# Attention transposes on TensorE: 64-row tile pairs instead of whole 128-row tiles, with new instruction orders

## The chip, the cores and the metric

The program runs on the 8 cores of one Trainium2 chip, without communication between them. Each core takes half of one of the four batches of 2048 tokens, so 1024 tokens, and the context and weights whole. A time is device microseconds of the slowest core for one execution; a kernel's time is the median of several.

## What is computed

The reference is one cross-attention block and a feed-forward block, all in fp32. `_layernorm` has no gain.

```python
x = x + attention(_layernorm(x), ctx_1024)   # 16 heads of 32, 512 wide, 128 context tokens
    qp = q @ w_q.T + b_q;  kp = ctx @ w_k.T + b_k;  vp = ctx @ w_v.T + b_v
    attn = softmax(einsum('bhtd,bhsd->bhts', qh, kh) * D ** -0.5)
    out = einsum('bhts,bhsd->bhtd', attn, vh) @ out_w.T + out_b
x = x + tanh(_layernorm(x) @ weight @ aux_weight1 @ aux_weight2 + bias)
```

## The kernel before

A core works on four tiles t = 0 to 3 of 256 tokens, each as two halves s of 128 rows. Every fp32 product but one is made of three passes over numbers split in a high half and a low half (type fp32r); a step that writes the high half on ScalarE (`xhi`, `qhi`, `chi`, `zhi`, `fhi`) is followed by one on VectorE that writes the low half (`xlo`, `qlo`, `clo`, `zlo`, `flo`). The three feed-forward matrices are folded into one first (W, WH).

The steps of TensorE for a tile are: XT, the transposes of the normalised input; Q.t.c, the queries of four chunks c; S.t.half, the scores of half of the heads; T, the transposes of the probabilities; X.t.half, the context; O.t.s, the output projection; Z.t.s, the transposes of the second layer norm; F.t.s, the feed-forward product (the last tile's second half in two parts). K, KT and V make keys and values once.

**Units.** The probabilities of a tile are 8 units n of 4 slots, a slot being 128 tokens by 128 keys; units 0 to 3 are half 0, 4 to 7 half 1. S.t.half (line 744) writes four units into the four score banks, 48 matmuls on 32-row tiles, one bank a head. Per unit follow the maximum on VectorE (`max`, line 553), four exponentials with their sums on ScalarE (`exp`, line 479), the reciprocal on VectorE (`rec`), the normalisation on GpSimd (`norm`, line 456), the transposes on TensorE (`T`, line 760) and a copy of the result out of its bank (`copy`, line 384) on VectorE or ScalarE. S.t.half waits for the exponentials of the four units before it (line 748), since they read the same banks. Half 0 of the tiles 1 and 2 goes another way, by 32 x 32 transposes on VectorE (`tp`) and DMAs (`move`), so T has 24 units.

**Banks.** All other steps share the banks 4 to 7. `dense_banks` (line 131) deals them out in turn in the order of TensorE's steps; a step waits, in `dense_bank` (line 681), until the step four places ahead of it has been read. For a T step that is the copy of its unit.

**Orders.** What each engine does in which order is written in the table ORDER (lines 66 to 118), one string for each engine, and the order of the loads in LOADS; every engine runs its list in that order and waits on semaphores.

## Time and profile before

| what | us |
|---|---|
| median of the runs | 152.12 |
| lowest run | 151.8 |
| the profiled execution's own time | 152.71 |
| its span, from the first to the last instruction of the slowest core | 150.9 |
| spans of the eight cores | 149.5 to 150.9 |

The profile is that of core 5, the slowest. PE is TensorE's matmuls, PEld its weight loads, DVE VectorE, ACT ScalarE, POOL GpSimd. A row of a timeline begins with the start from the span's start, in us, and the length; matmuls overlap, so how long a group holds the engine is read from its start to the start of the row behind it. In square brackets stand idle time ahead of the row and what ended it.

### The profile page before, as it was taken

What the parts mean: (1) busy time and instruction counts of PE and PEld (TensorE: products, weight loads), DVE (VectorE), ACT (ScalarE), POOL (GpSimd) and SP (SyncE); (2) the same over time, 40 slices, a digit from 0 to 9 for tenths busy, and PEclk for the clock granted to TensorE, in tenths of its full rate; (3) what the DMA queues carried; (4) which work ended last, traced back from release to release, by engine and by line L of the source; (5) the groups of instructions that cost most, each with busy time, mean ns of one, the idle gap of its engine ahead of it and who ended that gap; (6) DMA issues with size and microseconds to landing.
All of it is one profiled execution on the core that took longest, in us unless ns stands there. A gap on an engine that the chain in (4) does not pass through costs nothing.

```text
span 150.9 us, 3466 instructions; the slowest of 8 cores (149.5 to 150.9 us)
## 1 busy us (share of the span) xinstructions
PE 143.2 (95%) x1222; PEld 122.0 (81%) x1222; DVE 117.6 (78%) x247; ACT 90.6 (60%) x342; POOL 76.0 (50%) x77
## 2 busy tenths in 40 slices
...
GB/s 150 212 317 325 293 331 331 325 281 274 17 4 2 0 4 0 7 0 4 95 105 80 4 2 91 93 107 61 2 76 0 0 74 69 0 0 0 74 69 139
DMA packets 8321, 15.17 MB, mean 101 GB/s; under 512 B 1392, under 2 KB 1648, under 8 KB 8304
## 3 DMA queue, kind: packets, MB, share of 16 engines
...
q8 instruction: 10, 0.16, 0.5%
...
## 4 chain that ended last, share of the span: by engine, by line
PE 80%; DMA 5%; ACT 5%; DVE 4%; SPq 1%; issue 1%; DVEq 1%; ACTq 0%
PE ps L656 51%; PE ps L754 7%; PE ps L663 6%; PE ps L765 6%; DMA x_sb<-in_x 5%; PE ps L782 5%; PE ps L678 4%; ACT probs L485 4%; SPq L412 1%; DVE neg_max L555 1%; DVE xn_t L570 1%; ACT q L506 0%; DVE st L598 0%; DVE work L354 0%; DVE probs_t L390 0%
## 5 line engine op out<-in xcount | busy, mean ns | idle before, releaser
L485 ACT ACTIVATE probs<-ps,neg_max 128x128 f32<-128x128 f32 x128 | 45.1, 401 | 7.8 <-DVE neg_max L555 6.4
L459 POOL TENSOR_TENSOR probs<-probs,rden 128x512 f32<-128x512 f32 x32 | 32.9, 1046 | 16.1 <-DVE rden L560 16.1
L485 ACT ACTIVATION_READ_ACCUMULATOR probs<-ps,neg_max 128x1 f32 x128 | 30.9, 242 | 0.0
L555 DVE TENSOR_REDUCE neg_max<-ps 128x4 f32<-128x512 f32 x32 | 20.3, 678 | 0.6 <-PE ps L754 0.6
L656 PE MATMUL ps<-xn_t,wq_hi 128*128 128x256 f32 x128 | 19.6, 285 | 0.1
L656 PE MATMUL ps<-wo_hi,ctx_o 128*128 128x512 f32 x64 | 17.1, 397 | 0.4 <-ACT ctx_o L493 0.2
L656 PEld LDWEIGHTS ps<-xn_t,wq_hi 128*128 128x128 f32 x128 | 16.7, 188 | 0.6 <-DVE probs_t L390 0.3
L656 PEld LDWEIGHTS ps<-wo_hi,ctx_o 128*128 128x128 f32 x64 | 11.6, 188 | 3.0 <-issue 0.8
L453 POOL TENSOR_TENSOR rstd<-ve,minus_half 128x1 f32<-128x1 f32 x8 | 5.0, 630 | 17.8 <-DVE ve L619 17.8
L754 PEld LDWEIGHTS ps<-keys,q 32*128 32x128 f32 x384 | 11.4, 186 | 2.6 <-issue 2.6
L754 PE MATMUL ps<-keys,q 32*128 32x128 f32 x384 | 12.5, 274 | 0.5 <-ACT probs L485 0.4
L765 PE MATMUL ps<-ident,probs 128*128 128x128 f32 x96 | 12.3, 274 | 0.0
L765 PEld LDWEIGHTS ps<-ident,probs 128*128 128x128 f32 x96 | 10.8, 141 | 0.9
L342 POOL TENSOR_TENSOR x_sb<-x_sb,b_o 128x512 f32<-128x512 f32 x8 | 10.5, 1338 | 0.0
L299 POOL TENSOR_TENSOR w_lo<-w_raw,w_hi 128x512 fp32r<-128x512 f32 x5 | 6.5, 1300 | 7.5 <-ACT w_hi L294 4.4
L656 PE MATMUL ps<-xn_t,wq_lo 128*128 128x256 f32 x64 | 10.1, 279 | 0.0
L299 POOL TENSOR_TENSOR wv_lo<-wv_raw,wv_hi 128x512 fp32r<-128x512 f32 x3 | 4.0, 1326 | 11.7 <-DVE wv_hi L294 11.7
L512 ACT CAST zn_t_hi<-ps 128x512 fp32r<-128x512 f32 x6 | 3.5, 587 | 9.2 <-PE ps L678 9.2
L506 ACT ACTIVATE q<-ps,b_q 128x256 fp32r<-128x256 f32 x16 | 7.5, 534 | 2.7 <-PE ps L656 2.7
L517 ACT ACTIVATE work<-work 128x512 f32<-128x512 f32 (+1 forms) x9 | 5.5, 606 | 5.9 <-DVE work L589 5.9
L354 POOL TENSOR_TENSOR work<-work,x_sb 128x512 f32<-128x512 f32 x4 | 5.2, 1291 | 7.2 <-ACT work L517 7.2
L390 DVE COPY probs_t<-ps 128x512 f32<-128x512 f32 x13 | 8.5, 681 | 0.3 <-PE ps L765 0.3
(106 smaller groups left out, 315.1 us busy)
## 6 DMA issues: line engine op xcount, KB each, us to landing
...
```

The source lines that it names most:

```text
L299: eng.tensor_tensor(lo[w][:, part], raw[w][:, part], hi[w][:, part].bitcast(F32), ALU.subtract).then_inc(whole_lo[w] if w in WHOLE else w_ ...
L342: eng.tensor_tensor(x_sb[t][:, s], x_sb[t][:, s], b_o[:], ALU.add).then_inc(biased, 1)
L390: copy(dst, bank("T", t, n).rearrange("p (i b k) -> p i b k", i=SLOTS, b=BLOCKS)).then_inc(copied[n], 1)
L459: nc.gpsimd.tensor_tensor(unit(t, n), unit(t, n), by_row, ALU.mult).then_inc(norm_done, 1)
L485: last = nc.scalar.activation(unit(t, n)[:, :, i], scores, ACT.Exp, bias=neg_max[:, n, i:i + 1], accum_out=den[:, n, i:i + 1])
L506: nc.scalar.activation(q[t % 2][HI][:, c], bank("Q", t, c)[:, 0:TOK], ACT.Identity, bias=b_q[:, c:c + 1]).then_inc(q_hi, 1)
L555: nc.vector.tensor_reduce(neg_max[:, n], by_slot(ps[:, SCORE_BANKS[n % HG]]), AX.X, ALU.max, negate=True).then_inc(max_done, 1)
L656: last = nc.tensor.matmul(dst, lhs(a, k), rhs(b, k), start=(j == 0 and k == 0), stop=(j == len(passes) - 1 and k == C - 1))
L663: last = nc.tensor.matmul(dst, lhs(a, k), rhs(b, k), start=(k == 0 and (a, b) == (HI, HI)), stop=(k == C - 1 and (a, b) == RHS_LOW_LAST[-1]))
L754: last = nc.tensor.matmul(by_slot(ps[:, SCORE_BANKS[h]])[:, i], q[t % 2][a][rows, CH * half + c, s * P:(s + 1) * P], keys[b][rows, CH * ha ...
L765: last = nc.tensor.transpose(by_slot(dst)[:, i], src, ident[:])
L782: last = nc.tensor.matmul(dst[HD * h:HD * (h + 1), c * TOK:(c + 1) * TOK], vals[:, f:f + HD], by_token(probs_t[half][:, :, h], c), start=T ...
```

## The change

A T step now takes two units, a pair, and two banks. Each of the 8 slots of the pair is cut into its upper and its lower 64 rows; the two are transposed by matmuls on two 64-row tiles of the array, in turn, the upper half into the first bank, the lower into the second. A step has 16 matmuls with 64 columns in place of two steps with 4 matmuls of 128 columns each. It waits for the normalisation of the pair's second unit. A copy still moves one bank of 512 columns, but a bank now holds half of the rows of two units, so a unit's number n in `copied` is 2 x pair + part. All orders and the order of the loads are new: X.0.0 stands behind S.1.1, Z.0.0 ahead of S.2.0, X.2.0 and X.2.1 behind S.3.1; of the 24 copies VectorE makes 17 where it made 13. On GpSimd `lo.w1.2` is new at the front and one more `ynorm` at the end.

```diff
--- before.py
+++ after.py
@@ -41,6 +41,8 @@
 TOK = SUB * P
 SLOTS = CH * SUB
 UNITS = HALVES * HG
+PAIRS = UNITS // 2
+ROWS = P // 2
...
-w0.0 w1.0 w1.1 wk.3 w0.1 x0 w1.2 w0.2 wk.0 w0.3 w1.3 ctx w2.1 wk.1 w2.3 wk.2 w2.2 w2.0 x1 bk wq.0 wq.3 wq.2 wq.1
...
+w0.0 w1.0 w1.1 w0.1 x0 w0.2 w1.2 w0.3 w1.3 wk.3 ctx w2.0 wk.1 wk.0 wk.2 w2.1 w2.2 w2.3 wv.1 bq wq.3 wq.1 wq.0 bk
...
-        Q.1.3 XT.2.0 XT.2.1 S.0.1 V.0.0 T.0.0 T.0.1 Q.2.0 Q.2.1 T.0.2 S.1.0 T.0.3 T.0.4 T.0.5 T.0.6 Q.2.2 Q.2.3
...
+        Q.1.3 XT.2.0 XT.2.1 S.0.1 V.0.0 Q.2.0 Q.2.1 T.0.0 S.1.0 T.0.1 T.0.2 Q.2.2 Q.2.3 T.0.3 S.1.1 X.0.0 X.0.1
...
@@ -134,6 +136,7 @@
     for name, t, n in steps_of("tensor"):
         if name in ("V", "T", "X", "O", "Z", "F") or (name, t) == ("W", 1) or (name == "XT" and t) or (name == "Q" and (t or n)):
             order.append((name, t, n))
+    order = [place for step in order for place in ((step + (0,), step + (1,)) if step[0] == "T" else (step,))]
     bank = {step: POOL_BANKS[i % len(POOL_BANKS)] for i, step in enumerate(order)}
     return bank, dict(zip(order[len(POOL_BANKS):], order))
 
@@ -153,7 +156,7 @@
 
     def count_transposed(t, n):
 
-        return sum((u, m // HG) not in by_dma and (u, m) <= (t, n) for u in range(TILES) for m in range(UNITS))
+        return sum((u, 2 * m // HG) not in by_dma and (u, m) <= (t, n // 2) for u in range(TILES) for m in range(PAIRS))
 
     def count_copied(t, n):
 
@@ -272,7 +275,7 @@
             "O": lambda eng, t, s: wait(eng, y_done, SUB, t, s), "Z": lambda eng, t, s: wait(eng, zn_lo, SUB, t, s),
             "F": lambda eng, t, n: wait(eng, arg_done, SUB, t, n), "W": lambda eng, j, c: wait(eng, fold_lo, C, j, c),
             "V": lambda eng, *_: eng.wait_ge(vals_done, 1),
-            "T": lambda eng, t, n: eng.wait_ge(copied[n], count_copied(t, n)),
+            "T": lambda eng, t, pair, part: eng.wait_ge(copied[2 * pair + part], count_copied(t, 2 * pair + part)),
             "X": lambda eng, t, half: wait(eng, ctx_lo, HALVES, t, half),
         }
 
@@ -382,12 +385,13 @@
                 eng.wait_ge(ready["T"], count_transposed(t, last))
 
         def copy_probs_t(eng, copy, t, n):
-            half, h = divmod(n, HG)
+            (pair, part), half = divmod(n, 2), n // HG
             eng.wait_ge(ready["T"], count_transposed(t, n))
 
             wait(eng, ready["X"], HALVES, t - 1, half)
-            dst = probs_t[half][:, :, h].rearrange("p b i k -> p i b k")
-            copy(dst, bank("T", t, n).rearrange("p (i b k) -> p i b k", i=SLOTS, b=BLOCKS)).then_inc(copied[n], 1)
+            blocks, heads = slice(2 * part, 2 * part + 2), slice(2 * (pair % 2), 2 * (pair % 2) + 2)
+            dst = probs_t[half][:, blocks, heads].rearrange("p b h i k -> p (h i) b k")
+            copy(dst, bank("T", t, pair, part).rearrange("p (i b k) -> p i b k", b=2, k=BLOCK)).then_inc(copied[n], 1)
 
         block = ctx.enter_context(nc.Block())
 
@@ -680,8 +684,8 @@
 
             def dense_bank(*step):
                 if step in before:
-                    name, t, n = before[step]
-                    has_been_read[name](pe, t, n)
+                    name, *which = before[step]
+                    has_been_read[name](pe, *which)
                 return bank(*step)
 
             def key_chunk(_, k):
@@ -757,12 +761,17 @@
                                                     stop=((a, b) == RHS_LOW_LAST[-1]), tile_position=(HD * h, 0))
                 return last
 
-            def transpose_probs(t, n):
-                dst = dense_bank("T", t, n)
-                wait(pe, norm_done, UNITS, t, n)
-                for i in range(SLOTS):
-                    src = probs[:, n // HG, (n % HG * SLOTS + i) * KEYS:(n % HG * SLOTS + i + 1) * KEYS]
-                    last = nc.tensor.transpose(by_slot(dst)[:, i], src, ident[:])
+            def transpose_probs(t, pair):
+
+                tiled_banks = [dense_bank("T", t, pair, part) for part in range(2)]
+                wait(pe, norm_done, UNITS, t, 2 * pair + 1)
+                for j in range(2 * SLOTS):
+                    at = (2 * pair % HG * SLOTS + j) * KEYS
+                    for part, dst in enumerate(tiled_banks):
+                        rows = slice(ROWS * part, ROWS * (part + 1))
+                        last = nc.tensor.transpose(dst[:, ROWS * j:ROWS * (j + 1)],
+                                                   probs[rows, 2 * pair // HG, at:at + KEYS], ident[rows, rows],
+                                                   tile_position=(ROWS * part, 0))
                 return last
 
             def by_token(ap, c):
```

The first place is TensorE from S.1.0 (the first row, scores of tile 1) to S.1.1. Line 656 is the queries Q.2.2 and Q.2.3, 765 transposes, 782 the context X.0.0. Before:

```order
L754 MATMUL ps<-keys,q 128x128 x48
L765 MATMUL ps<-ident,probs 128x128 x16
L656 MATMUL ps<-xn_t,wq_hi 128x256 x4
L656 MATMUL ps<-xn_t,wq_lo 128x256 x4
L656 MATMUL ps<-xn_t,wq_hi 128x256 x8
L656 MATMUL ps<-xn_t,wq_lo 128x256 x4
L656 MATMUL ps<-xn_t,wq_hi 128x256 x4
L765 MATMUL ps<-ident,probs 128x128 x4
L782 MATMUL ps<-probs_t,vals 32x256 x8
L754 MATMUL ps<-keys,q 128x128 x48
```

After (lines 758, 772, 660 and 791 are those steps):

```order
L758 MATMUL ps<-keys,q 128x128 x48
L772 MATMUL ps<-ident,probs 128x64 x32
L660 MATMUL ps<-xn_t,wq_hi 128x256 x4
L660 MATMUL ps<-xn_t,wq_lo 128x256 x4
L660 MATMUL ps<-xn_t,wq_hi 128x256 x8
L660 MATMUL ps<-xn_t,wq_lo 128x256 x4
L660 MATMUL ps<-xn_t,wq_hi 128x256 x4
L772 MATMUL ps<-ident,probs 128x64 x16
L758 MATMUL ps<-keys,q 128x128 x48
L791 MATMUL ps<-probs_t,vals 32x256 x16
```

Four units ahead of the queries and one behind them became two pair steps ahead and one behind, and the context went behind the second scores.

The second place is VectorE at the same time, from `qlo.2.0`. Line 555 is maxima, 390 copies of transposes, 560 reciprocals. Before, `max.1.0`, `max.1.1`, `copy.0.3`, `copy.0.4`:

```order
L575 SCALAR_TENSOR_TENSOR q<-ps,b_q,q 128x256 x2
L555 TENSOR_REDUCE neg_max<-ps 128x4 x2
L390 COPY probs_t<-ps 128x4x4x32 x2
L560 RECIPROCAL rden<-den 128x4
L555 TENSOR_REDUCE neg_max<-ps 128x4 x2
L560 RECIPROCAL rden<-den 128x4
L390 COPY probs_t<-ps 128x4x4x32 x2
```

After, `max.1.0`, `copy.0.2`, `max.1.1`, `max.1.2`, `rec.1.0`, `max.1.3`, `copy.0.3`, `copy.0.4`:

```order
L579 SCALAR_TENSOR_TENSOR q<-ps,b_q,q 128x256 x2
L559 TENSOR_REDUCE neg_max<-ps 128x4
L394 COPY probs_t<-ps 128x8x2x32
L559 TENSOR_REDUCE neg_max<-ps 128x4 x2
L564 RECIPROCAL rden<-den 128x4
L559 TENSOR_REDUCE neg_max<-ps 128x4
L394 COPY probs_t<-ps 128x8x2x32 x2
L564 RECIPROCAL rden<-den 128x4
```

The first copy comes one maximum earlier than a copy did, the second, `copy.0.3`, two maxima later.

The third place is TensorE from S.3.0 to S.3.1. Line 678 is Z.1.0, 656 F.0.1 and F.1.0, 765 transposes, 782 the context X.2.0 and X.2.1. Before:

```order
L754 MATMUL ps<-keys,q 128x128 x48
L678 MATMUL ps<-ident,work 128x128 x4
L656 MATMUL ps<-wf_hi,zn_t_hi 128x512 x4
L656 MATMUL ps<-wf_lo,zn_t_hi 128x512 x4
L656 MATMUL ps<-wf_hi,zn_t_lo 128x512 x4
L656 MATMUL ps<-wf_hi,zn_t_hi 128x512 x4
L656 MATMUL ps<-wf_lo,zn_t_hi 128x512 x4
L656 MATMUL ps<-wf_hi,zn_t_lo 128x512 x4
L765 MATMUL ps<-ident,probs 128x128 x16
L782 MATMUL ps<-probs_t,vals 32x256 x16
L754 MATMUL ps<-keys,q 128x128 x48
```

After:

```order
L758 MATMUL ps<-keys,q 128x128 x48
L682 MATMUL ps<-ident,work 128x128 x4
L660 MATMUL ps<-wf_hi,zn_t_hi 128x512 x4
L660 MATMUL ps<-wf_lo,zn_t_hi 128x512 x4
L660 MATMUL ps<-wf_hi,zn_t_lo 128x512 x4
L772 MATMUL ps<-ident,probs 128x64 x16
L660 MATMUL ps<-wf_hi,zn_t_hi 128x512 x4
L660 MATMUL ps<-wf_lo,zn_t_hi 128x512 x4
L660 MATMUL ps<-wf_hi,zn_t_lo 128x512 x4
L772 MATMUL ps<-ident,probs 128x64 x16
L758 MATMUL ps<-keys,q 128x128 x48
L791 MATMUL ps<-probs_t,vals 32x256 x16
```

A pair step stands behind each of the two feed-forward products, and both context steps went behind the scores.

## Rows read from the trace of the kernel before

**Rows 1.** Busy time of each engine, page part 1: us (share of the span) xinstructions
```profile
PE 143.2 (95%) x1222; PEld 122.0 (81%) x1222; DVE 117.6 (78%) x247; ACT 90.6 (60%) x342; POOL 76.0 (50%) x77
```

**Rows 2.** The chain that ended last, page part 4: share of the span by engine
```profile
PE 80%; DMA 5%; ACT 5%; DVE 4%; SPq 1%; issue 1%; DVEq 1%; ACTq 0%
```

**Rows 3.** Waits of TensorE, whole span: us in total, times, longest us
```profile
PE ps L663 <- DVE w_hi L294: 0.5, 1, 0.5
PE ps L754 <- ACT probs L485: 0.4, 1, 0.4
PE ps L656 <- ACT ctx_o L493: 0.2, 1, 0.2
```

**Rows 4.** Windows between scores steps: length, busy PE, PEld, DVE, ACT, POOL; clock, DMA
```profile
42.83:51.73 8.90, 8.52 (x105) 8.07 (x105) 8.35 (x20) 7.74 (x38) 4.89 (x4) 1.00 0.00 1
51.73:60.20 8.47, 8.47 (x97) 7.70 (x97) 8.21 (x20) 8.21 (x39) 8.32 (x8) 1.00 0.01 2
60.20:68.37 8.17, 7.99 (x109) 6.89 (x109) 7.37 (x17) 7.08 (x37) 6.54 (x7) 1.00 0.01 3
68.37:77.77 9.40, 9.24 (x96) 7.18 (x96) 8.40 (x18) 8.20 (x38) 1.60 (x2) 1.00 0.27 65
77.77:90.56 12.79, 12.79 (x150) 11.04 (x150) 11.67 (x30) 9.68 (x40) 8.15 (x8) 1.00 0.16 38
90.56:100.00 9.44, 9.44 (x96) 8.19 (x92) 8.83 (x19) 6.64 (x34) 2.34 (x3) 1.00 0.35 95
100.00:111.34 11.34, 11.34 (x126) 9.02 (x125) 8.27 (x21) 8.51 (x38) 7.09 (x8) 1.00 0.17 40
111.34:127.57 16.23, 16.03 (x156) 12.93 (x153) 13.32 (x29) 12.08 (x45) 13.67 (x13) 1.00 0.14 50
127.57:145.70 18.13, 18.13 (x96) 15.22 (x96) 10.55 (x20) 4.00 (x8) 4.83 (x5) 1.00 0.08 30
```

**Rows 5.** Window of the exponentials behind S.1.0, line L485 alone
```profile
62.54:68.22 5.68, 5.68 (x32) 1.00 0.01 3
```

**Rows 6.** Timeline of VectorE behind S.1.0: start us, length us, line, operation, xcount
```profile
61.81 1.29 DVE L555 TENSOR_REDUCE neg_max<-ps 128x4 f32<-128x512 f32 x2 [0.29 <-PE ps L754]
63.02 1.28 DVE L390 COPY probs_t<-ps 128x512 f32<-128x512 f32 x2
```

**Rows 7.** Groups of VectorE by line: xcount | busy us, mean ns | idle before
```profile
L555 DVE TENSOR_REDUCE neg_max<-ps 128x4 f32<-128x512 f32 x32 | 20.3, 678 | 0.6 <-PE ps L754 0.6
L390 DVE COPY probs_t<-ps 128x512 f32<-128x512 f32 x13 | 8.5, 681 | 0.3 <-PE ps L765 0.3
```

**Rows 8.** Timeline of TensorE, transposes at 99 and 122 us: start, length
```profile
99.04 0.60 PE L765 MATMUL ps<-ident,probs 128*128 128x128 f32 x4
99.47 0.60 PE L678 MATMUL ps<-ident,work 128*128 128x128 f32 x4
...
122.06 2.78 PE L765 MATMUL ps<-ident,probs 128*128 128x128 f32 x24
124.77 2.02 PE L782 MATMUL ps<-probs_t,vals 128*32 128x256 f32 x32
```

**Rows 9.** Timeline of TensorE from S.1.0 to S.1.1
```profile
59.67 0.60 PE L765 MATMUL ps<-ident,probs 128*128 128x128 f32 x4
60.20 1.56 PE L754 MATMUL ps<-keys,q 32*128 32x128 f32 x48
61.69 1.97 PE L765 MATMUL ps<-ident,probs 128*128 128x128 f32 x16
...
67.22 1.07 PE L782 MATMUL ps<-probs_t,vals 128*32 128x256 f32 x16
68.37 1.56 PE L754 MATMUL ps<-keys,q 32*128 32x128 f32 x48
```

**Rows 10.** Group of TensorE weight loads of L765: xcount | busy us, mean ns
```profile
L765 PEld LDWEIGHTS ps<-ident,probs 128*128 128x128 f32 x96 | 10.8, 141 | 0.9
```

**Rows 11.** Timeline of TensorE at the start without breaks
```profile
13.28 1.19 PE L663 MATMUL ps<-w_hi 128*128 128x512 f32 x4 [0.52 <-DVE w_hi L294]
```

More of the change, by code:

```diff
@@ L103 @@
[L103 to L105 removed]
+        lo.w0.0 hi.w1.1 lo.w1.0 hi.w0.1 xstat.0.0 lo.w0.2 hi.w0.3 xnorm.0.1 xnorm.0.0 lo.w0.3 hi.ctx.0 lo.w1.3
+        lo.ctx.0 lo.wk.3 lo.wk.1 lo.w2.0 lo.wk.0 lo.wk.2 lo.w2.1 hi.w2.3 lo.w2.2 flo.0.0 flo.0.1 flo.0.2 hi.wq.3
@@ L106 @@
+        arg.3.2 res2.3.1 res2.3.2
 """,
     "gpsimd": """
[L108 to L111 removed]
```

77 lines of the change are left out of this document (37 added, 40 removed).

## The prediction

> **What bounds the kernel now.** I read the first part of the page first: TensorE is busy for 143.2 of the 150.9 us, VectorE for 117.6, ScalarE for 90.6, GpSimd for 76.0 [rows 1]. So a shorter TensorE step looks like shorter time. The chain that ended last says the same, 80% TensorE, and the waits say that TensorE hardly stands still once it runs without breaks from 13.28 us: 0.5 us there, 0.4 before a scores step and 0.2 before a projection [rows 2, 3].
>
> Then I cut the middle into stretches from one scores step to the next, because each S step may start only when the four exponentials of the scores before it are done (they share the four score banks). Rows 4 give eight such starts, and two more cuts: the start of the projection O.3.0 at 127.57 and the last matmul at 145.70. TensorE fills nearly all of each stretch. But a stretch has a second floor. In the third (60.20 to 68.37) the exponentials run from 62.54 to 68.22 without a gap, 5.68 of 5.68 us [rows 5], and S.1.1 starts 0.15 later. They can't start earlier: S itself and the first maximum come ahead, 61.81 + 0.68 [rows 6, 7]. So 1.6 + 0.7 + 5.7 + 0.2 = 8.2 us is a floor of any stretch, and the first three (8.90, 8.47, 8.17) stand on it or just above. In those, less TensorE work gives idle time and nothing else; in the later ones (9.40, 12.79, 9.44, 11.34, 16.23, 18.13) it counts.
>
> **The transposes.** Before, 24 transposes take 2.71 us, from 122.06 to the next step at 124.77 [rows 8]: 0.113 us each, 0.45 a unit, 10.8 for 24 units. A pair step now has 16 matmuls with 64 columns for two units. Bounds: if the two tiles run side by side and half the columns cost half, 8 x 0.056 = 0.45 us a pair; if they run one after the other, 16 x 0.056 = 0.90, which is what two units cost now. The nearest row is the scores step, where four row tiles work, each into its own bank: 48 matmuls, each with its weight load, in 60.20 to 61.69 [rows 9], 0.0155 us an instruction. A pair step issues 32 such instructions: 0.50 us. I take that: 12 x 0.50 = 6.0 us, 4.8 less than before. It rests on tiles of other row groups overlapping, which the scores step does: a matmul of 128 columns would take 48 x 0.113 = 5.4 us there, not 1.49.
>
> A rule of the Trainium skill speaks against half of this (TensorE: Matmul & The Clock Gate, Part 3, The mechanism): a weight load runs beside a matmul only where the row groups differ. By it the next load of each 64-row tile waits for the matmul before it, and a pair would come to some 0.9 us; that is the third rival below, worked out there from the rows. The trace so far differs from the rule: 96 loads of 141 ns in the mean [rows 10] go with matmuls that follow each other in 113 ns, so loads and matmuls of the same rows overlap.
>
> What the tiling adds: TensorE goes into another tile shape and back. Four transposes take 0.43 us before other 128-row work (99.04 to 99.47) and 0.53 before scores (59.67 to 60.20) [rows 8, 9], so 0.10 going in, and a little less coming out; I take 0.12 a change (bounds 0 and 0.3, the 0.20 that O.3.0 waited [rows 3] and some more). Scores and context steps change shape already. Counting from V.0.0 on, the old order has 18 changes, the new one 27: 9 x 0.12 = 1.1 us. TensorE's own work thus falls by 4.8 - 1.1 = 3.7 us.
>
> **What of it shows, stretch by stretch** (times against the old stretch):
> - Head and first stretch: no transposes. The new load order brings x0 one load sooner and x1 some ten loads later, and W.0.2 now needs a low half that GpSimd makes behind xrstd.0.0. The old start at 13.28 waited 0.52 for a high half on VectorE [rows 11]. On GpSimd bias.0.0 now waits for bo, the last load, ahead of norm.0.0, though one bias less stands ahead of that; GpSimd was busy for 4.89 of the first stretch's 8.90 us [rows 4], and those 4 us of slack cover it. I take 0, bounds -0.5 and +0.5.
> - Second, 8.47: T.0.0 costs 0.62 where three units cost 1.3; the floor of 8.2 stops it. -0.3.
> - Third, 8.17: on the floor, 0. Here TensorE will idle some 2 us. T.0.1 and T.0.2 take 1.0, then Q.2.2 and Q.2.3 reuse their banks, and Q.2.3 waits for the copy of T.0.1's second bank. On VectorE that copy stands behind a maximum, a copy, two maxima, a reciprocal and a maximum: 1.6 us after S.1.0 they begin, five x 0.62 + 0.1, then the copy's 0.68 [rows 6, 7]: 5.5 us, where TensorE was ready at 4.4. Behind the waiting Q.2.3 stand T.0.3 and S.1.1, which start no later than the exponentials let them. X.0.0 is moved out behind S.1.1, 1.0 us [rows 9], so TensorE owes it.
> - Fourth, 9.40: X.0.0 comes in (+1.0), the transposes Z.0.0 too, now ahead of S.2.0 (+0.5), and wait for the layer norm of the output just projected (+0.1). +1.6.
> - Fifth, 12.79: without Z.0.0 (-0.5); 16 transposes (-1.8) become two pairs (+1.0) and two changes (+0.24); T.1.3 takes the bank of F.0.0 and waits for its bias, a VectorE pass of 0.7 that TensorE covers half of (+0.35). -0.7.
> - Sixth, 9.44: one unit less (-0.43). -0.4.
> - Seventh, 11.34: 16 transposes (-1.8) and both X.2 (-1.9) leave, two pairs with two changes each come (+1.5). -2.2.
> - Eighth, 16.23: X.2 comes in (+1.9); seven units (-3.2) become four pairs (+2.0) with two changes more (+0.24); three waits that the long transposes used to cover: O.2.0 for the second context half, T.3.2 for the bias of F.1.1, and T.3.3 and X.3.0 for copies, 0.3 to 0.4 each (+1.0). +2.0.
> - Ninth, 18.13 and the end behind it: the same work, 0.
>
> Sum: -0.3 + 1.6 - 0.7 - 0.4 - 2.2 + 2.0 = 0.0. On the profiled execution's own 152.71 us that gives 152.7; that execution stands 0.6 over the median of the runs, 152.12, so I predict **152.1**. VectorE gets four of the 24 copies from ScalarE, 4 x 0.68 = 2.7 us [rows 7], two high halves less; its idle time, 150.9 - 117.6, holds that, but in the third stretch it is what Q.2.3 waits for. ScalarE's saving of as much is no help where exponentials follow each other. Each copy has its old size, so copies cost as before; they now start in twos.
>
> **Rivals.**
> 1. *TensorE stays the bound everywhere.* If the third stretch is no floor (later steps fill the hole), all of -3.7 shows: 148.4. For it: TensorE's longest waits add up to 1.1 us in 150 [rows 3], so a list of orders exists that hides everything else. Against: 5.68 of 5.68 in rows 5, and the list in front of us moves X.0.0 out of the stretch that has room for it.
> 2. *Part of it:* the eighth stretch without its three waits, and the fourth with Z.0.0 hidden, gives -1.5: 150.6.
> 3. *The tiles don't run side by side* (slower). Place: the eight pair steps behind the fourth stretch. Price 0.40 each = 3.2, less about half of the waits that longer steps cover again, 0.5: +2.7, 154.8. It decides from some 0.60 us a pair on, where eight pairs have eaten 0.8. For it: no row shows a transpose in a row tile. Against: the scores step.
> 4. *VectorE falls behind:* the extra copies in front of maxima hold back one exponential chain after another by one pass, 0.6 in each of the stretches four to eight: +3, 155.1. For it: VectorE is busy for 11.67 of 12.79 us in the fifth stretch [rows 4]. Against: 8.27 of 11.34 in the seventh, to which two of the copies go.
>
> **How the numbers follow.** A measurement of this kernel can tell about 2% (3.0 us, so 149.1 and 155.2) from no change. Forecast, between 151.0 and 153.5: 0.50. Rival 2: 0.16, rival 1: 0.15, rival 3: 0.12, rival 4: 0.07. Faster by over 2%: most of rival 1, 0.13. Slower by over 2%: the upper parts of rivals 3 and 4 (a tile change at 0.3 adds 1.6 to either), 0.12. Within 2%: 0.75. The range takes in rivals 1, 2 and 3 at their values, and rival 4's just; it leaves out the lower half of rival 1 and the upper parts of 3 and 4, together some two in ten with what I haven't thought of: 148.4 to 155.2.
>
> **What would show it.** Right: transposes of 64 columns with starts some 31 ns apart, 0.5 us a step; TensorE idle by 1 to 2 us between S.1.0 and S.1.1, with Q.2.3 released by a VectorE copy, and that stretch still 8.2 us; S.2.0 later than 77.77 by about a microsecond; S.3.1 earlier than 111.34 by some two, and O.3.0 at the old 127.57 within one. Wrong: S.1.1 less than 7.8 us behind S.1.0 (then there is no floor, rival 1); a pair step of 0.9 us (rival 3); exponentials that wait for maxima behind copies in several stretches (rival 4); or a TensorE start without breaks well off 13.28.

## The result, and the profile after

The changed kernel took 166.39 us in the median of the first measurement (166.0 to 167.38), the kernel before 151.96 beside it: 1.0934 times as long, 95% interval 1.0897 to 1.0971. Forecast were 152.1 and a range to 155.2.

The first thing to look at is the list of the cores. Its columns are the span and the mean granted clock of TensorE:

```profile
core 0: 163.8 us, clock 0.829
core 1: 163.2 us, clock 0.829
core 2: 151.0 us, clock 0.989
core 3: 151.2 us, clock 0.989
core 4: 164.2 us, clock 0.827
core 5: 164.4 us, clock 0.828
core 6: 149.0 us, clock 0.999
core 7: 148.3 us, clock 0.999
```

The cores fall into pairs. Two pairs take 163 to 164 us at a clock near 0.83; the other two take 148.3 to 151.2, where the kernel before took 149.5 to 150.9 on all eight. Each of the five executions of this measurement had two or three such pairs (13 of 20 in all), not always the same ones. A pair with a mean clock below 0.85 is called *held* from here on. The page, which is that of core 5, shows it in parts 1, 2 and 4:

```profile
PE 157.1 (96%) x1318; PEld 133.2 (81%) x1318; DVE 120.9 (74%) x249; ACT 90.5 (55%) x340; POOL 77.6 (47%) x77
...
PEclk9998888888888888888888888888888888888888
...
PE 94%; DVE 3%; issue 1%; ACT 0%; DVEq 0%
```

TensorE is busy for 157.1 us, not 143.2 [rows 1], and is 94% of the chain, not 80% [rows 2], though its own work should have shrunk. The clock leaves 9 (0.9 or more) in the fourth of 40 slices and doesn't come back. The same from the windows of core 5 (length, PE busy, clock, DMA share, GB/s), and then of core 0 of the kernel before:

```profile
12.00:14.00 2.00, 2.00 (x9) 0.94 0.91 236
14.00:16.00 2.00, 1.93 (x8) 0.81 1.22 371
```

```profile
16.00:18.00 2.00, 2.00 (x10) 1.00 1.03 354
18.00:20.00 2.00, 2.00 (x13) 0.89 1.08 383
20.00:22.00 2.00, 2.00 (x9) 0.81 0.94 280
22.00:24.00 2.00, 2.00 (x10) 0.93 1.08 369
...
30.00:32.00 2.00, 2.00 (x10) 0.97 1.04 308
32.00:34.00 2.00, 2.00 (x10) 0.81 0.94 227
...
36.00:38.00 2.00, 2.00 (x19) 0.95 0.72 263
```

1.00 is the level of 2.4 GHz and 0.50 that of 1.2; 0.81 lies between them. On these two cores TensorE was busy in all of the 2.00 us of the windows around the falls, and in the kernel before also around the two returns. So the kernel before had this clock too, twice for 4 to 5 us on this core, and got rid of it. The changed kernel fell some 5 us earlier (13.4 against 18.8, from the 0.94 and the 0.89 of two windows), and a held pair kept it to the end. Ratios here and below leave out executions in which one die lagged behind the other, so they are not the quotients of the medians.

What a held clock costs, from the groups of TensorE (xcount | busy us, mean ns), first core 7 at 1.00, then core 5 at 0.81:

```profile
L660 PE MATMUL ps<-xn_t,wq_hi 128*128 128x256 f32 x128 | 19.5, 284 | 1.1 <-DVE probs_t L394 1.1
L758 PE MATMUL ps<-keys,q 32*128 32x128 f32 x384 | 12.5, 274 | 0.6 <-ACT probs L489 0.5
L772 PE MATMUL ps<-ident,probs 64*128 64x64 f32 x192 | 8.2, 227 | 0.7 <-issue 0.7
```

```profile
L660 PE MATMUL ps<-xn_t,wq_hi 128*128 128x256 f32 x128 | 21.7, 308 | 0.8 <-DVE probs_t L394 0.8
L758 PE MATMUL ps<-keys,q 32*128 32x128 f32 x384 | 14.6, 303 | 0.1
L772 PE MATMUL ps<-ident,probs 64*128 64x64 f32 x192 | 8.8, 242 | 0.4 <-issue 0.4
```

By busy time the queries take 11% longer, the scores 17%, the transposes 7%. In the sum core 5 ends 15 to 16 us behind cores 6 and 7.

To judge the forecast's own steps, look at core 7, whose clock stayed at 1.00. These are the windows that answer to [rows 4], cut at its own scores steps (columns as there):

```profile
40.34:49.26 8.92, 8.50 (x105) 8.02 (x105) 8.88 (x16) 7.84 (x39) 8.22 (x7) 1.00 0.00 1
49.26:58.32 9.06, 8.08 (x100) 7.17 (x101) 7.73 (x22) 7.40 (x37) 8.74 (x9) 1.00 0.01 2
58.32:66.50 8.18, 6.81 (x120) 6.10 (x121) 7.28 (x18) 6.91 (x36) 6.13 (x7) 1.00 0.01 2
66.50:77.48 10.98, 10.70 (x116) 8.12 (x117) 10.25 (x23) 8.82 (x39) 4.89 (x6) 1.00 0.30 73
77.48:89.85 12.37, 12.11 (x161) 10.02 (x161) 11.15 (x26) 9.58 (x40) 7.88 (x8) 1.00 0.11 29
89.85:98.84 8.99, 8.99 (x93) 7.81 (x89) 8.18 (x16) 6.57 (x34) 2.75 (x4) 1.00 0.45 116
98.84:107.98 9.14, 9.14 (x110) 7.30 (x109) 8.28 (x21) 7.41 (x36) 7.29 (x8) 1.00 0.12 29
107.98:126.15 18.17, 17.48 (x224) 13.16 (x221) 15.06 (x32) 11.19 (x42) 12.30 (x12) 1.00 0.09 31
126.15:144.49 18.34, 18.34 (x96) 15.40 (x96) 10.71 (x22) 4.39 (x9) 8.21 (x8) 1.00 0.11 43
```

The kernel before is its core 5, as in [rows 4]:

| stretch | before | forecast | after | change forecast | change found |
|---|---|---|---|---|---|
| 1 | 8.90 | 8.9 | 8.92 | 0 | 0.0 |
| 2 | 8.47 | 8.2 | 9.06 | -0.3 | +0.6 |
| 3 | 8.17 | 8.2 | 8.18 | 0 | 0.0 |
| 4 | 9.40 | 11.0 | 10.98 | +1.6 | +1.6 |
| 5 | 12.79 | 12.1 | 12.37 | -0.7 | -0.4 |
| 6 | 9.44 | 9.0 | 8.99 | -0.4 | -0.45 |
| 7 | 11.34 | 9.1 | 9.14 | -2.2 | -2.2 |
| 8 | 16.23 | 18.2 | 18.17 | +2.0 | +1.9 |
| 9 | 18.13 | 18.1 | 18.34 | 0 | +0.2 |

Timeline of TensorE on core 7 from S.1.0 to S.1.1, against [rows 9]:

```profile
58.32 1.56 PE L758 MATMUL ps<-keys,q 32*128 32x128 f32 x48 [0.30 <-ACT probs L489]
59.85 1.21 PE L772 MATMUL ps<-ident,probs 64*128 64x64 f32 x32
61.34 0.74 PE L660 MATMUL ps<-xn_t,wq_hi 128*128 128x256 f32 x4 [0.28 <-DVE probs_t L394]
...
63.80 0.74 PE L660 MATMUL ps<-xn_t,wq_hi 128*128 128x256 f32 x4 [0.77 <-DVE probs_t L394]
```

The 32 matmuls of two pair steps take 1.21 us, the last of them about 0.23; the 31 starts ahead of it are thus 0.032 apart, and a pair step takes 0.50 us. Q.2.3 (63.80) waits 0.77 us for a copy of VectorE.

### The profile page after: what moved, and what is told of

Read it like the earlier page. It is cut to its first block, busy times and chain, and to the rows that moved or that the text cites. A ratio compares the mean times of both kernels' runs of the same rounds, so it can differ in the third digit from the quotient of the medians.

```text
span 164.4 us, 3646 instructions; the slowest of 8 cores (148.3 to 164.4 us)
## 1 busy us (share of the span) xinstructions
PE 157.1 (96%) x1318; PEld 133.2 (81%) x1318; DVE 120.9 (74%) x249; ACT 90.5 (55%) x340; POOL 77.6 (47%) x77
## 4 chain that ended last, share of the span: by engine, by line
PE 94%; DVE 3%; issue 1%; ACT 0%; DVEq 0%
PE ps L660 56%; PE ps L667 9%; PE ps L758 9%; PE ps L682 6%; PE ps L791 5%; PE ps L772 4%; PE ps L647 4%; DVE neg_max L559 1%; DVE probs_t L394 1%; DVE work L593 0%; DVE work L357 0%; ACT work L521 0%; DVE probs L532 0%; DVE rden L564 0%; DVEq L315 0%
## 5 line engine op out<-in xcount | busy, mean ns | idle before, releaser
L660 PE MATMUL ps<-xn_t,wq_hi 128*128 128x256 f32 x128 | 21.7, 308 | 0.8 <-DVE probs_t L394 0.8
L660 PEld LDWEIGHTS ps<-xn_t,wq_hi 128*128 128x128 f32 x128 | 19.3, 219 | 1.6 <-DVE probs_t L394 1.2
L660 PE MATMUL ps<-wo_hi,ctx_o 128*128 128x512 f32 x64 | 19.5, 441 | 0.3
L758 PEld LDWEIGHTS ps<-keys,q 32*128 32x128 f32 x384 | 13.5, 217 | 1.7 <-issue 1.5
L758 PE MATMUL ps<-keys,q 32*128 32x128 f32 x384 | 14.6, 303 | 0.1
L593 DVE TENSOR_TENSOR work<-ps,b_f 128x512 f32<-128x512 f32 (+1 forms) x9 | 5.7, 631 | 9.2 <-PE ps L660 5.4
L394 DVE COPY probs_t<-ps 128x512 f32<-128x512 f32 x17 | 11.3, 681 | 1.5 <-PE ps L772 1.5
L297 ACT CAST w_hi<-w_raw 128x512 fp32r<-128x512 f32 x8 | 4.9, 619 | 9.5 <-DMA w_raw<-in_w_t 7.4
L772 PEld LDWEIGHTS ps<-ident,probs 64*128 64x128 f32 x192 | 7.4, 147 | 3.2 <-issue 3.0
L660 PEld LDWEIGHTS ps<-xn_t,wq_lo 128*128 128x128 f32 x64 | 9.9, 219 | 0.0
## 6 DMA issues: line engine op xcount, KB each, us to landing
wq_raw<-in_wq_t SPq DMA_DIRECT2D x4, 256.0 KB, 11.2
```

The source lines that it names most:

```text
L394: copy(dst, bank("T", t, pair, part).rearrange("p (i b k) -> p i b k", b=2, k=BLOCK)).then_inc(copied[n], 1)
L660: last = nc.tensor.matmul(dst, lhs(a, k), rhs(b, k), start=(j == 0 and k == 0), stop=(j == len(passes) - 1 and k == C - 1))
L758: last = nc.tensor.matmul(by_slot(ps[:, SCORE_BANKS[h]])[:, i], q[t % 2][a][rows, CH * half + c, s * P:(s + 1) * P], keys[b][rows, CH * ha ...
L772: last = nc.tensor.transpose(dst[:, ROWS * j:ROWS * (j + 1)], probs[rows, 2 * pair // HG, at:at + KEYS], ident[rows, rows], tile_position= ...
```

## The experiments

Two questions were open: what holds the clock, and what the change is worth where nothing holds it. The kernels ran in groups, on five chips, with the kernel before beside each group (e1 to e4, e5 to e8, e9 to e12, e13 to e15, e16 to e18); which chip the first measurement had is not on record. None of the five chips showed what the first measurement did: there the eight cores of the kernel before had mean clocks of 0.975 to 0.986; here, in its 75 executions without a held pair, 598 of 600 cores had 0.99 or more. The table puts repeats together. *Partly* are executions with a pair between 0.85 and 0.96; the last three columns leave both kinds out.

| kernel | executions | held | partly | median us | span of cores at 0.99 or more, median | cores below 0.99 |
|---|---|---|---|---|---|---|
| before | 91 | 16 | 0 | 152.03 | 149.3 | 2 of 600 |
| changed (e5, e9, e13, e16) | 37 | 5 | 3 | 153.83 | 149.5 | 45 of 232 |
| whole tiles (e1, e6) | 12 | 2 | 0 | 155.31 | 151.7 | 14 of 80 |
| early part of before (e2, e17) | 12 | 0 | 0 | 157.12 | 151.4 | 34 of 96 |
| before with the new early part (e3, e18) | 12 | 1 | 0 | 155.65 | 149.9 | 81 of 88 |
| TensorE's early order of before (e4, e7, e15) | 24 | 0 | 0 | 154.25 | 150.0 | 55 of 192 |
| fill (e8) | 6 | 3 | 0 | 155.59 | 152.9 | 0 of 24 |
| holds between (e10) | 6 | 0 | 0 | 154.03 | 149.6 | 10 of 48 |
| before, holds first (e11) | 12 | 0 | 0 | 152.00 | 149.3 | 1 of 96 |
| early values weight (e12) | 12 | 0 | 0 | 152.66 | 149.4 | 5 of 96 |
| fewer waits (e14) | 12 | 0 | 0 | 152.79 | 149.2 | 13 of 96 |

### Which part of the change holds the clock: e1 to e4

**e1**, the changed kernel with whole transposes:

```diff
-                for j in range(2 * SLOTS):
-                    at = (2 * pair % HG * SLOTS + j) * KEYS
-                    for part, dst in enumerate(tiled_banks):
...
+                for part, dst in enumerate(tiled_banks):
+                    for i in range(SLOTS):
+                        at = ((2 * pair + part) % HG * SLOTS + i) * KEYS
+                        last = nc.tensor.transpose(by_slot(dst)[:, i], probs[:, 2 * pair // HG, at:at + KEYS], ident[:])
```

> The changed kernel with all its new orders and loads, but each pair step transposes its two units as eight whole 128-row tiles, unit by unit, one bank each, and the copies are those of before. Theory A (the loss is the granted clock, and what brings it down stands in the part of the program ahead of the first probability transposes, at 13 to 14 us): the clock still falls there to about 0.81 on at least one pair of cores of each die and stays, time 164 to 168 us; cores that keep the full clock end at 150 to 153 us, since 24 units go back to about 0.45 us each (10.8 us against 0.55 us x 12 = 6.6 us, so up to 4 us more TensorE work than the changed kernel's 148.3 to 151.2). Theory B (the pairs of 64-row tiles keep the clock down): at most a short stretch at 0.81 as before, all cores at 0.97 or more, 151 to 154 us. Theory C (it is chance, as the one execution of the kernel before at 167.4): some of the runs near 152, some near 166.

**e2**, the changed kernel with the loads and orders of before ahead of S.0.0 (on ScalarE ahead of exp.0.0, on VectorE ahead of max.0.0, on GpSimd ahead of bias.0.0):

```diff
-        WH.0.0 HOLD.0.0 HOLD.0.1 HOLD.0.2 W.0.0 WH.0.1 W.0.1 WH.0.2 W.0.2 WH.0.3 W.0.3 XT.0.0 XT.0.1 K.0.0 K.0.1
-        K.0.2 K.0.3 W.1.0 W.1.1 W.1.2 W.1.3 Q.0.0 Q.0.1 Q.0.2 KT.0.0 Q.0.3 XT.1.0 XT.1.1 S.0.0 Q.1.0 Q.1.1 Q.1.2
+        WH.0.0 W.0.0 HOLD.0.0 HOLD.0.1 WH.0.1 W.0.1 HOLD.0.2 WH.0.2 W.0.2 WH.0.3 W.0.3 XT.0.0 XT.0.1 K.0.0 K.0.1
+        K.0.2 K.0.3 W.1.0 W.1.1 W.1.2 W.1.3 KT.0.0 Q.0.0 Q.0.1 XT.1.0 Q.0.2 Q.0.3 XT.1.1 S.0.0 Q.1.0 Q.1.1 Q.1.2
...
```

> The changed kernel with the loads and, on all four engines, the orders of the kernel before up to the first scores step (steps before it that the two kernels give to different engines go by the kernel before); tile pairs, copies and later orders as changed. Theory A (the early part brings the clock down): all cores at 0.97 or more with a stretch at 0.81 between 17 and 38 us, time 149 to 153 us. Theory B (the later part, with its tile pairs and fewer gaps, does not let it come back): fall at 17 to 20 us as before and no return on one pair of a die, 163 to 168 us.

**e3** is the mirror of e2: the kernel before with the changed one's loads and orders ahead of S.0.0 (the diff above with its signs turned).

> The kernel before with the loads and the orders of the changed kernel up to the first scores step; transposes, copies and everything after it as before. Theory A: the clock falls at 13 to 15 us on at least one pair of cores of each die and stays at 0.81, time 164 to 170 us. Theory B: as the kernel before, 150 to 154 us, all cores at 0.97 or more.

**e4** takes TensorE's line of e2's diff alone.

> The changed kernel with TensorE's order alone, up to the first scores step, taken from the kernel before (of the three holding matmuls two stand behind the first fold chunk and one ahead of the third; the transposes of the keys ahead of the first queries); loads and conversions as changed. If TensorE's own order in the early part sets the fall of the clock (theory A1): all cores at 0.97 or more, 149 to 153 us. If the new loads and conversions set it (theory A2), or the later part does (theory B): one pair of cores a die stays at 0.81, 164 to 168 us.

Measured, as medians of all executions: 155.33 us (ratio 1.0204, interval 1.0172 to 1.0237), 157.82 (1.0382, 1.0356 to 1.0409), 156.46 (1.0288, 1.0236 to 1.0341) and 154.85 (1.0162, 1.0108 to 1.0215). One of the 24 executions was held, and 4 of 11 of the kernel before beside them, at 168.3 to 168.6 us. So neither the early part alone (e3) nor the later part alone (e2) nor the new orders with whole tiles (e1) holds the clock here. Theories A and B both fall in the form they were given. What the group can't say is whether the whole change would be held on this chip; that was e5. It does show something else: cores of e1 that kept their clock took 151.7 us in the median. The times of e2 and e3 say little of what either part is worth, as they are slow where the two parts meet: from S.0.0 to S.0.1 take 10.35 us in e2 and 10.93 in e3 (core 0 of each), 8.9 in both whole kernels.

### The program or the chip: e5 to e7, e9, e13, e15 to e18

**e5**, **e9**, **e13** and **e16** are the changed kernel itself, on four chips.

> The changed kernel itself, once more, on the chip that this group of runs gets. Theory K (the changed program as a whole brings the clock down wherever it runs, since neither its early part, e3, nor its later part, e2, does so alone): at least one pair of cores of each die at 0.81 to 0.83 in all or nearly all of six executions, 164 to 168 us. Theory C (it was the chip, or the hour, of the first measurement: the kernel before, too, had pairs of cores at 0.82 in 4 of the 11 executions beside e1 to e4): full clock on most cores in most executions, 150 to 155 us, and some executions with one pair at 0.82, about as often as the kernel before has them beside it.

> The changed kernel itself for the third time, as the measure for e10 to e12 on the same chip. If the share of executions with a pair of cores at 0.82 is the chip's (theory C): near that of the kernel before beside it (9 of 34 on the two chips so far), median 152.5 to 155 us where no pair is held, 165.5 to 167.5 where one is. If it is the changed program's (theory K): above it, as 5 of 13 beside 5 of 23 in e5 and 5 of 5 beside 1 of 4 in the first measurement.

> The changed kernel on whatever chip this group gets, beside the kernel before. So far: first measurement 5 of 5 executions with pairs of cores held near 0.82 (13 of 20 pairs), beside 1 of 4 of the kernel before; then 5 of 13 beside 5 of 23, and 0 of 6 beside 4 of 23. Theory C (the chip or the hour made the first result): if the kernel before shows full clock on undisturbed cores (0.99 or more), the changed kernel is held in at most half of its executions, and 152.5 to 155 us where it is not. If the kernel before shows short stretches near 0.81 on its other cores (mean clocks of 0.975 to 0.986, as in the first measurement), the changed kernel is held in all executions, 166 to 168 us. Theory K (the changed program): held in most executions in either case.

> The changed kernel on one more chip. On the four chips since the first measurement it was held in 5 of 25 executions, the kernel before in 16 of 74. If this chip is like the first (the kernel before with mean clocks of 0.975 to 0.986 on its other cores), theory C expects it held in all executions, 166 to 168 us; otherwise in at most half, and 152.5 to 155.5 us where it is not, 1% above the kernel before.

Measured: 154.47 us (1.0084, 1.0043 to 1.0125), 153.74 (1.0106, 1.0059 to 1.0153), 154.14 (1.0133, 1.0085 to 1.0181), 153.92 (1.0053, 1.0019 to 1.0086). Held were 5 of 13 executions, 0 of 6, 0 of 6 and 0 of 12; the kernel before was held in 5 of 23, 4 of 23, 3 of 17 and 0 of 17 on the same four chips. That is 5 of 37, all on one chip, against 12 of 80. Theory K, which expects most executions held, falls for these chips. In e16 three more had cores 2 and 3 at 0.91 to 0.92 and took 158.9 to 159.4, a thing that none of the 91 executions of the kernel before showed; with them it is 8 of 37, so a small difference between the two kernels isn't excluded.

**e6**, **e7** and **e15** repeat e1 and e4, **e17** and **e18** repeat e2 and e3, beside the changed kernel.

> e1 once more beside the changed kernel: all new orders, transposes of whole tiles. If the changed kernel is held at 0.82 here and this one is not (1 of 6 executions beside e1), the tile pairs are needed for it; if both are or neither is, they are not what decides. Undisturbed cores: 150.5 to 153.5 us as in e1, and if the changed kernel's undisturbed cores are at 148.3 to 151.2 as in its first profile, the tile pairs are worth about 2 us.

> e4 once more beside the changed kernel: TensorE's order up to the first scores step from the kernel before. If the changed kernel is held at 0.82 here and this one is not (0 of 6 beside e4), TensorE's early order is needed for it. Time 153 to 156 us as in e4; undisturbed cores 149 to 151.

> e4 and e7 for the third time: none held in 18 executions, beside 9 of 34 of the kernel before. On a chip where the changed kernel is held, theory A1 (TensorE's early order decides) expects 0 or 1 held; if it is held as often as the changed kernel, the count of 0 in 18 was chance or the chip's. Undisturbed: 153 to 155 us as before.

> e2 once more (the early part of the kernel before, the later part of the changed one). On a chip like the first: if the early part decides there, its clock returns as that of the kernel before does, and it takes 155 to 159 us; if the later part does, it is held in all executions, 166 to 170 us. On a chip like the four since: 156 to 159 us as in e2, hardly ever held.

> e3 once more (the early part of the changed kernel, the later part of the kernel before). On a chip like the first: if the early part decides, held in all executions, 166 to 172 us; if the later part does, 155 to 158 us. On a chip like the four since: 155 to 157.5 us as in e3, hardly ever held.

Measured: e6 155.53 us (1.0211, 1.0168 to 1.0255), e7 154.0 (1.0106, 1.0075 to 1.0137), e15 154.53 (1.0125, 1.0078 to 1.0172), e17 156.4 (1.0273, 1.0234 to 1.0313), e18 155.5 (1.0229, 1.0196 to 1.0263), one execution of e18's six held, at 172.46. TensorE's early order of before was held in none of 24 executions; against 5 of 37 that may be chance, and no group in which the changed kernel was always held came up to try it on. On e17's and e18's chip nothing of the first measurement was seen, so they only repeat. Settled is the tile pairs' worth: cores at full clock take 151.7 us with whole tiles and 149.5 with pairs, under the same orders, so 2.2 us.

### The holding matmuls: e10 and e11

```diff
-        WH.0.0 HOLD.0.0 HOLD.0.1 HOLD.0.2 W.0.0 WH.0.1 W.0.1 WH.0.2 W.0.2 WH.0.3 W.0.3 XT.0.0 XT.0.1 K.0.0 K.0.1
+        WH.0.0 W.0.0 HOLD.0.0 HOLD.0.1 WH.0.1 W.0.1 HOLD.0.2 WH.0.2 W.0.2 WH.0.3 W.0.3 XT.0.0 XT.0.1 K.0.0 K.0.1
```

This is e10, on the changed kernel; e11 has the opposite edit on the kernel before.

> The changed kernel with one edit: the three holding matmuls stand again where the kernel before has them (two behind the first fold chunk, one behind the second, in place of all three ahead of the first). e4 and e7, which have this and the place of the transposes of the keys from the kernel before, had no pair held in 18 executions. Theory H (the fold without matmuls of constants between its chunks is what brings the clock down early): none held, or 1 at most, where the changed kernel beside it has several; cores at full clock 0 to 0.7 us longer (3 x 0.22). If the place of the holds does not matter: held as often as the changed kernel beside it.

> The kernel before with one edit: all three holding matmuls ahead of the first fold chunk, as in the changed kernel. Theory H: pairs held at 0.82 more often than in the kernel before beside it (over half of the executions, 168 us); otherwise as often, and 0 to 0.7 us faster on cores at full clock, 151.5 to 152.5 us.

Measured: e10 154.03 us (1.0115, 1.0071 to 1.0159), none of 6 held, but the changed kernel beside it had none of 6 either, so this tells nothing. e11 152.0 (0.9987, 0.9966 to 1.0007), none of 12 held beside 4 of 23: on this chip the holds ahead of the fold do not bring the clock down. Theory H expected over half and falls there.

### The other 1%, a stretch at half clock: e8, e12, e14

In e5, e9, e13 and e16, 26 of the 29 executions without a held or partly held pair had at least one core below 0.99, and in 24 of them such a core was the last or shared the last place. What goes with it is in the first profile too. Core 2 of the changed kernel, windows and then the timeline:

```profile
50.00:52.00 2.00, 1.62 (x49) 1.00 0.04 8
52.00:53.00 1.00, 0.40 (x2) 0.96 0.00 0
53.00:54.00 1.00, 1.00 (x4) 0.50 0.00 0
...
56.00:57.00 1.00, 1.00 (x5) 0.84 0.00 0
```

```profile
52.60 1.82 PE L660 MATMUL ps<-wv_hi,ctx_t_hi 128*128 128x512 f32 x4 [0.88 <-DVE q L579]
```

TensorE stood for part of the time, waited 0.88 us ahead of V.0.0, and about then its clock went from 1.00 to 0.50 for 3.4 us, which costs some 1.7 us (an estimate, half of the 3.4). The waits are there on every core at full clock (0.65 to 0.71 us ahead of V.0.0 on the eight of e9), the fall on one or two of eight in most executions; the time is that of the last core.

**e8** adds matmuls of the identity at the waits, here ahead of V.0.0; they stand behind the wait for the bank that they write:

```diff
+            def fill(dst, times):
+                for _ in range(times):
+                    nc.tensor.matmul(dst[:, 0:P], ident[:], ident[:], start=True, stop=True)
...
                 dst = dense_bank("V", 0, 0)
+                fill(dst, 4)
```

> The changed kernel with matmuls of the identity (128x128) into the bank that the next step overwrites, where TensorE waits: four ahead of V.0.0, two ahead of XT.2.0, one or two ahead of T.0.3, T.1.3, T.2.3 and T.3.2 (11 in all). In the first profile of the changed kernel two cores had a stretch of 3.4 us at a granted clock of 0.5 (52.9 to 56.3 and 110.5 to 113.9), each right behind such waits, and both ended 2 to 3 us behind the best core. If the waits bring these stretches: none at 0.5 is left near 52 and 110 us, undisturbed cores 148 to 150 us, median at most 1 us above the best execution. If something else does: stretches at 0.5 as often as in the changed kernel beside it. The fill itself costs at most 11 x 0.22 = 2.4 us where nothing waits. On the level near 0.82 it should change nothing.

Measured: 162.51 us, 155.59 where nothing was held (1.0215, 1.0172 to 1.0257). No core of these three executions is below 0.99. The edit didn't fill the waits, though, as it was meant to: TensorE still waited 0.49 to 0.54 us ahead of V.0.0's fill (0.68 ahead of V.0.0 before), and the matmuls came behind the wait. Windows of e3's core 0, which has the longest waits (0.79 and 1.64 us), then a window and the timeline of e8's core 0:

```profile
48.00:50.00 2.00, 1.21 (x11) 1.00 0.00 0
50.00:52.00 2.00, 0.36 (x6) 0.94 0.00 0
52.00:54.00 2.00, 2.00 (x42) 0.50 0.03 8
```

```profile
52.00:54.00 2.00, 1.46 (x29) 1.00 0.00 0
```

```profile
53.04 1.16 PE L703 MATMUL ps<-ident 128*128 128x128 f32 x8 [0.54 <-DVE q L579]
```

That idle time brings the stretch is likely, not shown: from 45 to 56 us TensorE waits some 0.4 us in e11, nearly the kernel before (1 of 96 cores below 0.99), 0.7 in e8 (0 of 24), 1.1 in the changed kernel (45 of 232) and 2.4 in e3 (45 of 48), but 0.9 in e14 (13 of 96) and 1.0 in e12 below (5 of 96). So the waits alone don't order the kernels, and why one core falls and its neighbour with the same waits doesn't stays open.

But cores at full clock took 152.9 us, 3.4 more than without the fill, where 2.4 had been allowed, as the fill came on top of the waits: it cost more than the stretch. It was held in 3 of 6 executions, and "should change nothing" there can't be judged from so few.

**e12** moves one conversion on GpSimd, **e14** also two steps on VectorE:

```diff
-        lo.wo.2 lo.wo.3 lo.wv.0 bias.0.1 xrstd.3.0 lo.wo.0 norm.0.0 norm.0.1 norm.0.2 norm.0.3 norm.0.4 norm.0.5
+        lo.wv.0 lo.wo.2 lo.wo.3 bias.0.1 xrstd.3.0 lo.wo.0 norm.0.0 norm.0.1 norm.0.2 norm.0.3 norm.0.4 norm.0.5
```

```diff
-        xlo.1.0 xlo.1.1 max.0.0 max.0.1 max.0.2 max.0.3 hi.wv.0 hi.wo.2 rec.0.0 xnorm.2.1 xnorm.2.0 qlo.1.0 qlo.1.1
+        xlo.1.0 xlo.1.1 max.0.0 max.0.1 max.0.2 max.0.3 xnorm.2.0 hi.wv.0 hi.wo.2 rec.0.0 xnorm.2.1 qlo.1.0 qlo.1.1
...
-        max.1.3 copy.0.3 copy.0.4 rec.1.1 tp.1.0 copy.0.5 rec.1.2 rec.1.3 tp.1.1 qlo.2.2 qlo.2.3 tp.1.2 tp.1.3
+        copy.0.3 max.1.3 copy.0.4 rec.1.1 tp.1.0 copy.0.5 rec.1.2 rec.1.3 tp.1.1 qlo.2.2 qlo.2.3 tp.1.2 tp.1.3
```

> The changed kernel with one edit: on GpSimd the low half of the values' weights (lo.wv.0) stands ahead of two of the output weights', so that it ends near 47 us and not near 50. It takes away TensorE's wait of 0.68 us ahead of V.0.0. If the waits between 47 and 53 us together bring the stretch of 3.4 us at a granted clock of 0.5 (18 of 94 undisturbed cores in e5, nearly none of 42 in e8, where these waits were filled with matmuls): cores between 0.85 and 0.99 of the clock in under 1 of 20 cases near 53 us, and executions without a held pair at 151 to 152.5 us, 1 to 2 us below the changed kernel beside it. If not: as the changed kernel, 152.5 to 155 us. On the level near 0.82 it should change nothing.

> e12 with two more moves on VectorE: xnorm.2.0 right behind max.0.3 (XT.2.0 waited 1.03 us for it in e12), copy.0.3 ahead of max.1.3 (Q.2.3 waited 0.77 us for its bank). If TensorE's waits between 47 and 67 us are what the path pays: 0.68 + 0.18 + 0.77 = 1.6 us less on cores at full clock than the changed kernel beside it, 147.2 to 148.5 against 149 to 150, and no stretch at 0.5 near 53 us (one near 111 may stay); median of executions without a held pair 150.5 to 151.5 us, 0.5 to 1% faster than the kernel before. If what VectorE does later for it is then late (S.1.1 waits for max.1.3, Q.2.0 for xlo.2.0): as the changed kernel.

e12 took 152.66 us (1.005, 1.0016 to 1.0084) beside the changed kernel's 153.74, with 5 of 96 cores below 0.99 where that one had 8 of 48; in its profile the two such stretches lie near 111 us, none near 53. The gain of 1.1 us lies in the expected 1 to 2, the time 0.16 above the expected 152.5, and the reason given for it was wrong. V.0.0 didn't wait for lo.wv.0, which ended at 49.81 on core 7, but for its bank, which qlo.1.2 had to read. VectorE on core 7 of the changed kernel:

```profile
49.82 1.25 DVE L607 TENSOR_SCALAR ve<-mv 128x2 f32<-128x2 f32 x1
50.98 0.86 DVE L579 SCALAR_TENSOR_TENSOR q<-ps,b_q,q 128x256 fp32r<-128x256 f32 x2
```

and on core 1 of e12:

```profile
45.73 2.85 DVE L309 TENSOR_SCALAR xn<-x_sb,mv,rstd 128x512 f32<-128x512 f32 x2
...
50.92 0.17 DVE L607 TENSOR_SCALAR ve<-mv 128x2 f32<-128x2 f32 x1
```

The pass over two columns (line 607, in xstat.3.0) takes 1.25 us in the one and 0.17 in the other, and the long one ends where a pass of GpSimd ends (bias.0.1, 49.77 + 1.27). e12 shifted the meeting: now the two xnorm passes take 2.85 where they took 1.96, and 1.03 us of wait, for the bank that qlo.1.0 reads behind them, stand ahead of XT.2.0 with none at V.0.0. e14 took 152.79 us (1.0055, 1.0022 to 1.0088), not the 150.5 to 151.5 expected. TensorE's waits in the changed kernel, core 7, and in e14, core 3:

```profile
PE ps L660 <- DVE probs_t L394: 1.1, 2, 0.8
...
PE ps L772 <- issue: 0.7, 3, 0.3
```

```profile
PE ps L772 <- issue: 1.3, 3, 0.8
...
PE ps L660 <- DVE probs_t L394: 0.5, 2, 0.3
```

*Issue* stands where the profile shows no releaser. Some 0.6 us left Q.2.3 and came back one step later, ahead of T.0.3. By the order of the banks T.0.3 needs the one that copy.0.5 reads, and it starts 0.10 us behind that copy's end in both kernels. First copy.0.5 of the changed kernel, core 7, then copy.0.5 and T.0.3 of e14, core 3:

```profile
64.95 0.65 DVE L394 COPY probs_t<-ps 128x512 f32<-128x512 f32 x1
```

```profile
65.19 0.65 DVE L394 COPY probs_t<-ps 128x512 f32<-128x512 f32 x1
65.94 0.71 PE L772 MATMUL ps<-ident,probs 64*128 64x64 f32 x16 [0.82 <-issue]
```

S.1.1 stands behind T.0.3 but starts when the exponentials are done, 0.13 to 0.15 us behind the last of them in both, and 8.18 us behind S.1.0 in both: that is the floor. e14 is the quickest of the variants of the changed kernel on cores at full clock (149.2), and still no quicker than the kernel before; a version that beats both was not found.

## Why the prediction was wrong

**The step that failed** is one that says nothing: a change of the clock was put at nothing. The sum was made of stretches whose clock column reads 1.00 [rows 4], with 0 for the head, and took over the clock of the kernel before. In its place the first measurement showed two or three pairs of cores held, in the profile at 0.81 from 13 to 14 us to the end: 163.0 to 164.6 us, where pairs at full clock in the same executions took 148.3 to 151.8. The head of the trace before had stretches at 0.81, which the windows above show, and one of its three runs took 167.41 us, 15.3 above their median. Read as a rival, that had a price and a sign; no chance was put on it. Held executions of the kernel before took as much later, 167.5 to 168.6.

**Whether the change made it so is not settled.** Shown is that in the first measurement the loss is the held clock: pairs at full clock took 148.3 to 151.8 us, held ones 163.0 to 164.6. Shown is also that on four chips of the experiments the same program is held in 5 of 37 executions, like the kernel before in 12 of 80, and is otherwise 0.5 to 1.3% slower. Open is why all five executions were held the first time while three of the kernel before's four beside them were not; the fall came at 13 to 14 us, long ahead of the first 64-row transpose near 57, so the tile pairs can't have brought it; nor are they needed to keep it, as held pairs of the kernel before end at 0.82 too. That the chip of the first measurement made the difference fits, but was not shown: none of the five chips of the experiments showed it again.

The Trainium skill has a rule for the level (TensorE: Matmul & The Clock Gate, Part 1, Seeing it yourself): a limit on the current takes a whole die to 13/16 of the clock once a third core on it runs dense matmuls, and keeps it there while the load lasts. The level agrees, 0.81 in the windows. The rest differs here: all four cores of a die run the same program, TensorE busy for 95% of the span [rows 1], and it was pairs that fell, in 16 of 91 executions of the kernel before, each time with the other pair of the die at a mean of 0.99 or more.

**The steps for cores at full clock**, one by one:
- *The floor of a stretch*: right. The third took 8.18 us, with TensorE busy for 6.81 of it, and 8.18 again in e14, which took a wait of TensorE away inside it. Rival 1 falls with it.
- *A pair step of 0.50 us*: right, with starts 32 ns apart. By the weight-load rule of the Trainium skill that the prediction weighs (TensorE: Matmul & The Clock Gate, Part 3, The mechanism) it would have been some 0.9, an estimate; the trace differs. Rival 3 falls. By e1 and e6 the pairs are worth 2.2 us, of the 3.7 that the prediction let TensorE save.
- *Q.2.3 waits for a copy*: right, 0.77 us of the 1.1 worked out.
- *Stretches 4, 6, 7 and 8*: right to 0.1 us. The moved X and Z steps were worth what the rows said. In the eighth there is luck in it: the waits that show are shorter than the 0.3 to 0.4 each that were named (0.16 ahead of O.2.0, 0.24 ahead of T.3.2), and of the 1.2 us that the four pair steps cost beyond 4 x 0.50, as forecast, they are a third. Rivals 2 and 4 fall with these stretches. S.2.0 came 0.3 us earlier than at 77.77, not a microsecond later, as everything up to S.0.0 came 2.5 us earlier on core 7 than on core 5 before, whose clock had been at 0.81 (on e11's cores, at full clock, S.0.0 starts at 41.28 in the median, 1.5 ahead of core 5's 42.83). S.3.1 and O.3.0, 3.4 and 1.4 us earlier than before where two and none were said, are off by these 2.5 us, less what the second and the fifth stretch cost beyond the forecast.
- *Second stretch*: missed, -0.3 forecast, +0.6 found. V.0.0's wait for the bank of Q.1.2 was overlooked: with the new order qlo.1.2 stands behind xstat.3.0 on VectorE.
- *Sum*: 0.0 forecast, +1.3 by the windows of core 7 against core 5. Core 5 was quick in the seventh stretch, which takes 11.2 to 12.4 us on the cores of e11, the kernel before but for the place of three holds. From S.0.0 to the end of the last matmul the eight cores of e11 take 103.4 us and 28 cores of the changed kernel at full clock (profiles of the first measurement, e5, e9, e13, e16) 104.2, in the medians: +0.8.
- *The head*: right at full clock. S.0.0 starts at 41.28 in e11 and 40.98 in those 28 cores, -0.3, inside the bounds of 0.5. With an end that is 0.2 shorter this leaves +0.3; over all executions it is +0.2 (149.5 against 149.3).
- *The last core of eight*: missed. One or two cores were at half clock for 3.4 us behind waits of TensorE, and the last core sets the time: 153.83 against 152.03 for the kernel before, where the three executions without such a core took 151.7 to 153.6.
